# Two layer normalisations per batch moved from VectorE to ScalarE, in a three-stage sequence kernel

### What does this kernel compute?

```python
x = x + state_space(layernorm(x))   # silu(x Win + bin), scan with decay 0.9, y Wout + bout
x = x + moe(layernorm(x))           # 8 experts, the two best of each token, weighted by the softmax
x = x + attn(layernorm(x))          # linear attention: q, k, v, u; rotated q, k; norm of the output; u * out
x = x + moe(layernorm(x))           # the same experts again

def layernorm(x):                   # m, v over the 256 features of a token
    return (x - m) / sqrt(v + 1e-5)
```

### What was edited?

The two normalisations become ScalarE activations, x times rstd plus a shift, with both per partition. The shift, minus mean times rstd, is made by GpSimd in two further small operations behind the power. The calls move from VectorE's list to ScalarE's: at the head of a body for batch b+2, and behind the silu pieces (or the q pieces) for the routing of batch b-1. The aggregation of the next moments waits until the last normalisation is through. The routing functions are changed in the same way as those shown.

```diff
             def inv_std(b, p):            # GpSimd; route_inv_std likewise
...
-                pool.tensor_tensor(rstd[:, :], veps[:, :], minus_half[:, :], ALU.pow).then_inc(rs_done, 1)
+                pool.tensor_tensor(rstd[:, :], veps[:, :], minus_half[:, :], ALU.pow).then_inc(rs_pow, 1)
+                pool.wait_ge(rs_pow, 2 * q + 1)
+                pool.tensor_scalar(veps[:, :], mv[:, :, 0], -1.0, None, ALU.mult).then_inc(rs_pow, 1)
+                pool.wait_ge(rs_pow, 2 * q + 2)
+                pool.tensor_tensor(shift[:, :], veps[:, :], rstd[:, :], ALU.mult).then_inc(rs_done, 1)
...
             def normalise(b, p):          # route_normalise likewise, with rrstd, rshift, XNR
                 q = p * B + b
-                dve.wait_ge(rs_done, q + 1)
+                act.wait_ge(rs_done, q + 1)
                 if p or after_first(b):
-                    dve.wait_ge(t_done, q * KD)
+                    act.wait_ge(t_done, q * KD)
                 for t in range(T):
-                    last = dve.tensor_scalar(XN[:, t, :], X[:, bass.ds(b * T + t, 1), :].squeeze(1), mv[:, t, 0:1],
-                                             rstd[:, t:t + 1], ALU.subtract, ALU.mult)
+                    last = act.activation(XN[:, t, :], X[:, bass.ds(b * T + t, 1), :].squeeze(1), ACT.Identity,
+                                          scale=rstd[:, t:t + 1], bias=shift[:, t:t + 1])
                 last.then_inc(xn_done, 1)
...
             def a_body(b, parity, has1, has2, routes, ranks, turn_):     # ScalarE, state-space stage
+                if has2:
+                    normalise(b + 2, LN_A)
                 if has1:
                     inner(b + 1, (lambda: route_columns(b - 2, 0, parity)) if ranks else None)
                 elif ranks:
                     route_columns(b - 2, 0, parity)
+                if routes:
+                    route_normalise(b - 1, 0, 1 - parity)
                 if has2:
                     high_part(b + 2, LN_A, a_win, (b + 2) * MI)
...
+            normalise(0, LN_A)
             act.wait_ge(ld_win, 16)
             act.activation(win_h[:], win_raw, ACT.Copy).then_inc(win_hi, 1)
             high_part(0, LN_A, None, 0)
             act.wait_ge(ld_par, 16)
+            normalise(1, LN_A)
             act.wait_ge(g_done, 1)
             inner(0)
...
             def b_body(b, parity, has1, has2, routes, ranks):            # ScalarE, attention stage
                 if ranks:
                     route_columns(b - 2, 1, parity)
+                if has2:
+                    normalise(b + 2, LN_B)
                 if has1:
                     kv_parts(b + 1, range(T))
                     q_part(b + 1)
+                if routes:
+                    route_normalise(b - 1, 1, 1 - parity)
                 affine(b)
...
+            normalise(0, LN_B)
             high_part(0, LN_B, None, 0)
+            normalise(1, LN_B)
...
             def moments(b, p, ready=None, count=0):                      # VectorE; route_moments likewise
...
                 wait_apart(dve, st_done, q + 1)
+                if p or after_first(b):
+                    dve.wait_ge(xn_done, q)
...
             def a_body(b, parity, has1, has2, has3, routes, ranks):      # VectorE
                 if routes:
                     route_moments(b - 1, 0)
-                if has2:
-                    normalise(b + 2, LN_A)
                 if ranks:
                     route_slots(b - 2, 0, parity)
                 if has1:
-                    channels(b + 1, Y[1 - parity], (lambda: route_normalise(b - 1, 0, 1 - parity)) if routes else None)
+                    channels(b + 1, Y[1 - parity])
...
             def b_body(b, parity, has1, has2, has3, routes, ranks):      # VectorE
...
-                if has2:
-                    normalise(b + 2, LN_B)
...
-                if routes and has1:
-                    route_normalise(b - 1, 1, 1 - parity)
                 out_normalise(b)
-                if not has1:
-                    route_normalise(b - 1, 1, 1 - parity)
```

More of the change, by code:

```diff
@@ L127, in build @@
         stats, mv = sb("stats", [P, T, 6]), sb("mv", [P, T, 2])
-        veps, rstd = sb("veps", [P, T]), sb("rstd", [P, T])
+        veps, rstd, shift = sb("veps", [P, T]), sb("rstd", [P, T]), sb("shift", [P, T])
         XN = sb("XN", [P, T, D])
@@ L167, in build @@
         rstats, rmv = sb("rstats", [P, T, 6]), sb("rmv", [P, T, 2])
-        rveps, rrstd = sb("rveps", [P, T]), sb("rrstd", [P, T])
+        rveps, rrstd, rshift = sb("rveps", [P, T]), sb("rrstd", [P, T]), sb("rshift", [P, T])
         XNR = [sb(f"XNR{i}", [P, T, ROW]) for i in range(2)]
@@ L212, in build @@
         arg_step, arg_done, trig_done, trig_t, trig_n = (sem(n) for n in ("arg_step", "arg_done", "trig_done", "trig_t", "trig_n"))
-        st_done, mv_done, rs_add, rs_done = sem("st_done"), sem("mv_done"), sem("rs_add"), sem("rs_done")
+        st_done, mv_done, rs_add, rs_pow, rs_done = (sem(n) for n in ("st_done", "mv_done", "rs_add", "rs_pow", "rs_done"))
         xn_done, t_done, hi_done, lo_done = sem("xn_done"), sem("t_done"), sem("hi_done"), sem("lo_done")
@@ L218, in build @@
             sem("a_" + n) for n in ("win", "silu", "xg", "scan", "y", "out", "x1"))
+        r_pow = sem("r_pow")
         r_st, r_mv, r_add, r_rs, r_xn, r_t, r_xt, r_logit, r_lg, r_m8, r_mi, r_ei, r_gap = (
@@ L705, in high_part, with normalise, route_normalise @@
                     act.activation(XH[:, c, :], TB[c], ACT.Copy).then_inc(hi_done, 1)
+            def normalise(b, p):
+                q = p * B + b
+                act.wait_ge(rs_done, q + 1)
+                if p or after_first(b):
+                    act.wait_ge(t_done, q * KD)
+                for t in range(T):
+                    last = act.activation(XN[:, t, :], X[:, bass.ds(b * T + t, 1), :].squeeze(1), ACT.Identity,
+                                          scale=rstd[:, t:t + 1], bias=shift[:, t:t + 1])
+                last.then_inc(xn_done, 1)
+            def route_normalise(b, f, parity):
+                r = f * B + b
+                act.wait_ge(r_rs, r + 1)
+                if f or not isinstance(b, int) or b >= 2:
+                    act.wait_ge(r_scattered[parity], (r >> 1) * 2 * T * 16)
+                for t in range(T):
+                    last = act.activation(XNR[parity][:, t, 0:D], X[:, bass.ds(b * T + t, 1), :].squeeze(1), ACT.Identity,
+                                          scale=rrstd[:, t:t + 1], bias=rshift[:, t:t + 1])
+                last.then_inc(r_xn, 1)
             act.dma_start(win_raw, win.rearrange("(k p) n -> p k n", p=P)).then_inc(ld_win, 16)
@@ L826, in last_routing @@
             def last_routing(f, after):
-                if after == 4:
+                if after == 0:
+                    route_normalise(B - 1, f, 1)
+                elif after == 4:
                     route_copies(B - 1, f)
@@ L955, in route_inv_std @@
                 pool.wait_ge(r_add, r + 1)
-                pool.tensor_tensor(rrstd[:, :], rveps[:, :], minus_half[:, :], ALU.pow).then_inc(r_rs, 1)
+                pool.tensor_tensor(rrstd[:, :], rveps[:, :], minus_half[:, :], ALU.pow).then_inc(r_pow, 1)
+                pool.wait_ge(r_pow, 2 * r + 1)
+                pool.tensor_scalar(rveps[:, :], rmv[:, :, 0], -1.0, None, ALU.mult).then_inc(r_pow, 1)
+                pool.wait_ge(r_pow, 2 * r + 2)
+                pool.tensor_tensor(rshift[:, :], rveps[:, :], rrstd[:, :], ALU.mult).then_inc(r_rs, 1)
             def scatter(b, f, parity):
@@ L1134, in moments @@
                 last.then_inc(mv_done, 1)
-            def normalise(b, p):
-                q = p * B + b
-                dve.wait_ge(rs_done, q + 1)
-                if p or after_first(b):
-                    dve.wait_ge(t_done, q * KD)
-                for t in range(T):
-                    last = dve.tensor_scalar(XN[:, t, :], X[:, bass.ds(b * T + t, 1), :].squeeze(1), mv[:, t, 0:1],
-                                             rstd[:, t:t + 1], ALU.subtract, ALU.mult)
-                last.then_inc(xn_done, 1)
             def low_part(b, p):
@@ L1185, in route_moments @@
                 wait_apart(dve, r_st, r + 1)
+                if f or after_first(b):
+                    dve.wait_ge(r_xn, r)
                 for t in range(T):
@@ L1188, in route_moments @@
                 last.then_inc(r_mv, 1)
[L1190 to L1198, removed]
             def route_choice(b, f):
@@ L1321, in a_body @@
                 if not has1:
-                    route_normalise(b - 1, 0, 1 - parity)
                     tile_table(0, (2, 3))
@@ L1331, in _ @@
             moments(0, LN_A)
-            normalise(0, LN_A)
             dve.wait_ge(ld_par, 16)
@@ L1341, in _ @@
             moments(1, LN_A)
-            normalise(1, LN_A)
             channels(0, Y[0], lambda: low_part(1, LN_A))
@@ L1453, in last_routing @@
             def last_routing(f, after):
-                if after == 0:
```

(7 more changed lines are left out.)

### What did one profiled run look like?

How to read it: one execution, slowest core, us unless ns; L and a number is a source line. 1 busy time by engine, 2 the same in 40 slices (tenths; PEclk the granted TensorE clock), 3 DMA queues, 4 the chain that set the end, 5 groups by cost and what they waited for, 6 DMA issues and landing times.

```text
span 742.8 us, 14424 instructions
## 1 busy us (share of the span) xinstructions
PE 586.4 (79%) x3728; PEld 522.7 (70%) x3729; DVE 499.6 (67%) x1696; ACT 256.8 (35%) x538; POOL 413.0 (56%) x415
## 2 busy tenths in 40 slices
PE   2789888887878588679999797989985889677740
PEld 2668777776867478567888686877865789667740
DVE  4799989888658465765777757577557636435555
ACT  2544333340435254443322313132230254334520
POOL 2142777755677777852444635526245277767760
PEclk9899999997798988999999999999998788979985
DMA  9240221231666558620312414101201365657969
GB/s 320 94 130 15 72 73 59 72 115 59 190 186 190 168 160 272 201 82 1 58 29 58 86 44 72 58 1 59 82 34 59 91 190 163 197 156 242 305 202 339
DMA packets 64843, 92.56 MB, mean 125 GB/s; under 512 B 9464, under 2 KB 49283, under 8 KB 64780
## 3 DMA queue, kind: packets, MB, share of 16 engines
q1 hardware_dynamic: 41392, 41.63, 19.0%
q0 software_dynamic: 18592, 40.18, 17.3%
q10 hardware_dynamic: 4796, 9.99, 4.4%
HBM read 47.34 MB, written 48.59 MB: 129 GB/s over the span
## 4 chain that ended last, share of the span: by engine, by line
PE 41%; DVE 15%; issue 12%; POOL 11%; DMA 10%; ACT 3%; SPq 1%; POOLq 0%; DVEq 0%; ACTq 0%
POOL slots L972 7%; DMA chosen<-work,DEST 5%; PE ps L641 4%; PE ps L423 4%; PE ps L266 4%; PE ps L402 3%; PE ps L267 3%; PE ps L268 3%; DMA work<-chosen 3%; PE ps L501 3%; PE ps L502 3%; PE ps L503 3%; PE ps L488 2%; POOL chosen L1021 2%; DVE work L1155 2%
## 5 line engine op out<-in xcount | busy, mean ns | idle before, releaser
L972 POOL DMA_INDIRECT slots<-XNR,IDX x128 | 141.1, 1102 | 107.6 <-DVE IDX L1244 72.3
L1021 POOL DMA_INDIRECT chosen<-work,DEST x160 | 169.0, 1056 | 56.2 <-issue 38.4
L809 ACT ACTIVATE work<-ps,GW 128x256 f32<-128x256 f32 x160 | 67.1, 471 | 116.3 <-PE ps L504 59.2
L488 PE MATMUL ps<-con,work 128*128 128x128 f32 x320 | 55.5, 303 | 36.8 <-DMA work<-slots 20.9
L488 PEld LDWEIGHTS ps<-con,work 128*128 128x128 f32 x320 | 40.2, 155 | 42.4 <-issue 27.6
L402 PE MATMUL ps<-wout_s,work 128*128 128x256 f32 x256 | 63.2, 396 | 0.0
L501 PE MATMUL ps<-we_h,XH 128*128 x160 | 51.8, 324 | 5.7 <-DVE XL L1423 5.5
L501 PE MATMUL ps<-we_h,win_h 128*128 x160 | 50.9, 318 | 6.0 <-DVE win_l L1423 3.3
L402 PEld LDWEIGHTS ps<-wout_s,work 128*128 128x128 f32 x256 | 48.7, 200 | 6.4
L1411 DVE TENSOR_TENSOR IND<-BESIDE,EC 128x2 f32<-128x2 f32 x80 | 12.5, 157 | 56.7 <-DMA chosen<-work,DEST 56.6
L881 ACT ACTIVATE work<-ps 128x256 f32<-128x256 f32 x32 | 12.3, 384 | 107.6 <-PE ps L609 55.4
(11 more groups left out here) (188 smaller groups left out, 1656.3 us busy)
## 6 DMA issues: line engine op xcount, KB each, us to landing
work<-slots SPq DMA_DIRECT2D x160, 130.0 KB
work<-chosen ACTq DMA_DIRECT2D x8, 1024.0 KB
slots<-PAD SPq DMA_DIRECT2D x32, 130.0 KB
X<-chosen POOLq DMA_DIRECT2D x8, 512.0 KB, 5.9
out<-X SPq DMA_DIRECT2D x8, 512.0 KB, 5.5
work<-chosen SPq DMA_DIRECT2D x4, 1024.0 KB, 8.9
X<-x SPq DMA_DIRECT2D x1, 3072.0 KB, 19.5
chosen<-work,DEST POOLq DMA_INDIRECT x160, 3.2
```

What stands on the lines that cost most here:

```text
L488: last = pe.transpose(ET4[j][:, at:at + P], XR[:, 2 * j + v, c * P:(c + 1) * P], ident)
L809: act.mul(YO[:, s, :], GB[j % 2][:, v * D:(v + 1) * D], GW[:, s:s + 1]).then_inc(e_y, 1)
L972: pool.indirect_dma_start(out=slots[half], out_offset=bass.IndirectOffsetOnAxis(ap=IDX[parity][:, j:j + 1], axis=0), in_=XNR[parity][:, t, ...
L1021: pool.indirect_dma_start(out=chosen[half], out_offset=bass.IndirectOffsetOnAxis(ap=DEST[:, s:s + 1], axis=0), in_=YO[:, s, :], in_offset= ...
```

### How fast was the old version?

| | before |
|---|---|
| median time, us | 755.76 |
| the profiled execution's own time, us | 744.85 |
| its span in the profile, us | 742.8 |
| TensorE busy, us | 586.4 (79%) |
| VectorE busy, us | 499.6 (67%) |
| ScalarE busy, us | 256.8 (35%) |
| GpSimd busy, us | 413.0 (56%) |
| TensorE / VectorE busy from 90 to 130 us (state-space stage) | 35.15 / 36.56 of 40 |
| TensorE's first input products (L266) of two successive state-space bodies start at, us | 107.72 and 127.12 |
| TensorE / VectorE busy from 450 to 490 us (attention stage) | 34.90 / 28.92 of 40 |

### What did the forecast say?

TensorE was taken to set the first stage's pace. Loop +10, bodies outside it -7, start +3, attention stage +3 and +1 sum to about +10 us, less 1.5 for VectorE's chain: 764 us, range 748 to 776.

### Did it help?

New time over old: 1.0336, so slower.

The kernel after the change takes 777.41 us, the median of 4 runs (773.13 to 781.02), against 754.42 us before (750.29 to 756.51). The ratio is 1.0336, with a 95% interval from 1.0286 to 1.0387: slower by about 25 us by the ratio. The profiled execution has a span of 775.1 us, against 742.8 us; the one of before took 744.85 us, less than any of its four timed runs, so the spans differ by 32.3 us and the medians by only 23.0.

What follows compares the result with a forecast made beforehand.

Steps and rivals of the forecast that it cites:

- Slower, by a loop through ScalarE's order: State-space stage: batch b+2's normalisation ahead of batch b+1's first silu closes a loop in bodies of batches 3 to 5, +10 us.
- The loop's length: State-space stage: scatter, shift, normalisation, silu, two product groups, ranks, next scatter take about 22.7 us, against 19.4 before.
- The start: Start of the kernel: the first silu waits for batch 1's moments, scale and normalisation, +3 us.
- The gain in bodies outside the loop: State-space stage: three bodies no longer wait 2.4 us at the transposes of the routing rows, -7 us.
- VectorE's shorter chain to the first tile table: On the way to the first tile table: VectorE's chain gets shorter, a gain of 1.5 us.
- The attention stage: Two GpSimd operations delay the output's scale, five bodies at 0.65, +3 us; ScalarE's wait in the last body, +1.
- The way to the other side: State-space stage: scatters run faster, the loop closes within the old pace, time near 745 us; chance of faster 0.19.

### Why the direction was right and the size too small

The main cause: after the change ScalarE's list has the normalisation of batch b+2 ahead of the first silu of batch b+1. In three bodies that normalisation waits for a scale that GpSimd makes only behind eight scatters, and the silu behind it holds a bank (a part of the accumulation memory) that TensorE needs. TensorE waits 6.1 to 6.4 us in each of them, and comes out of the wait at half clock (0.50 to 0.58 over the 12 products that follow, against 1.00 before). With that one normalisation moved behind the second silu, and all else of the change kept, the kernel took 753.64 us, a ratio of 1.0028 to the kernel before on the same chip (750.82 us); the changed kernel has 1.0336.

- **Slower, by a loop through ScalarE's order: right.** The prediction's loop of scatter, weight remainder, scale, shift, normalisation, silu, two product groups and ranks is in the trace link by link. From the first scatter to the shift was forecast at 16.0 us and took 16.1 (109.20 to 125.26).
- **The loop's length: the step that failed.** The prediction said 22.7 us; three successive bodies took 25.2 to 25.8. Two terms were too small. The two product groups behind the silu were set at 1.4 us each, what they took before the change at a granted clock of 1.00, and took 4.7, 5.3 and 4.8 together: TensorE had stood 6.1 to 6.4 us, and the granted clock over the two groups was 0.58, 0.50 and 0.56, at or near the lower of its two levels, 0.50. That is 1.9 to 2.5 us per body, and the prediction had no term for it. The four ScalarE passes were set at 1.4 us, half of a pass twice as wide for each, and took 2.07: another 0.6. Between the ranks of the bodies of batches 2 and 5 the kernel after needed 76.2 us and the one before 59.7, so in these traces the loop cost 16.6 us and not 10. On the passes, the page "ScalarE: Activation LUTs" of the Trainium skill, under What ACT_TABLE_LOAD costs, gives 186 ns plus 0.833 ns per element, 93 ns more for each per-partition operand, and an overlap of 93 ns back to back; worked out for 256 elements with scale and bias this is an estimate of 585 ns. The trace agrees: 585 ns in the median, with a pass every 495 ns in a row of four.
- **The start: the other step that failed.** The prediction had 3 us, for the first silu of batch 0 behind batch 1's normalisation; that took 4.1. It held that, apart from this, only bodies with a scatter ahead of their scale would wait. But the first silu of batch 1 stood behind batch 2's normalisation, whose moments VectorE makes only behind batch 0's scans. The shift came at 39.4 us, TensorE waited 6.4 us, and the start cost 9.8.
- **The gain in bodies outside the loop: too large.** The prediction had 7 us, for three bodies that no longer wait 2.4 us for the routing rows. TensorE's waits for the routing rows did go. But what came back behind the loop is 4.6 us: the delay is 25.8 us at the ranks of the body of batch 5 and 21.2 at the experts' first slot. In front of the loop it is 0.5, from 9.8 at the first silu of batch 1 to 9.3 at the ranks of the body of batch 2.
- **VectorE's shorter chain to the first tile table: not seen.** The prediction had a gain of 1.5 us there. From the ranks of the body of batch 6 to the experts' first slot the kernel took 35.1 us, against 35.2 before.
- **The attention stage: the wait right, the loss behind it too small.** The prediction had 4 us: 0.65 at each of five bodies, for two GpSimd operations ahead of the output's scale, and 1 in the last, for ScalarE's wait ahead of the affine pass. TensorE's wait there did grow, by 0.63 to 0.81 us in five bodies. The stage lost 9.3 us. Four of these bodies took 135.4 us together instead of 129.3, more than twice what their waits grew by (2.8). In some of them TensorE's unchanged work took longer at a lower clock: in the kernel before with nothing but the two GpSimd operations added, one body had 31.64 us of work at 0.91, instead of 30.05 at 0.95. There the four bodies took 135.9 us, so these operations, and not ScalarE's passes, are enough for that loss. That the longer wait is what lowers the clock was not tested by itself. The last body lost 2.4 us, but it took 31.0 us also with the attention stage put back as it was, against 30.1 after the change and 27.7 before: this loss is not shown to come from the change there, and its cause stays open.
- **The way to the other side: not seen.** The prediction's rival was that the scatters would run faster with VectorE less busy, so that the loop would close within the old pace. They did not: from the first one to the end of the weight remainder it took 14.0 us, against 14.1 before.

Together the state-space stage carries 2.2%: with the attention stage put back as before, the kernel took 766.27 us, a ratio of 1.0218. The rest of the 3.4%, about 1.2%, goes with the attention stage, and by the intervals of the two ratios it may be 0.5 to 1.9%. The forecast of 764 us, with a range up to 776, fell short of 777.41. By the two traces the loop cost 6.6 us more than forecast, the start 6.8 and the attention stage 5.3, and two expected gains came out 3.4 us smaller. These add up to more than the medians show, as the trace of before is of an execution that was faster than its timed runs: 744.85 us, against a median of 754.42.

### What carries over to other kernels?

An engine that works its list in order passes a wait on to all that stands behind it: when an operation moves to another engine, ask for its place in that list when its operand comes, and what the next instructions there release. Moving work from VectorE to ScalarE did not hurt by itself: with the routing half alone moved, the kernel took 747.38 us against 750.82 on the same chip, a longer wait in the attention stage (2.2 us instead of 1.6) included. What hurt was one place in a list: the same call behind the second silu instead of ahead of the first took the ratio from 1.0336 to 1.0028. A long wait that is new to TensorE may have to be priced with the work behind it at half clock: in this stage 6.1 to 6.4 us of standing still cost 1.9 to 2.5 us more in the 12 products that followed, while a body with a wait of 1.46 us, in the kernel with the call moved, kept a clock of 1.00.

### What did the runs show of the hardware?

- A ScalarE pass over 128x256 took 0.585 us with scale and bias per partition, read from on-chip memory; 0.47 with a scale per partition and 0.38 with neither, both read from the accumulation banks. Four in a row took 2.07 us, one every 0.495.
- On GpSimd most additions and products on 128x4 numbers took 0.20 to 0.25 us and a power 1.04 us. The chain of two that was added, each waiting for the one ahead, took 0.62 us from the end of the power to the end of the shift (124.64 to 125.26 us), and TensorE's wait behind it in the attention stage grew by 0.63 to 0.81 us.
- TensorE's granted clock was 1.00 in the 18.7 us body without the long wait, of the kernel with the call moved, and 0.82 on average in the changed kernel's 25.75 us body with it: 0.50 in the 5.3 us right behind the wait.
